# Last attention of a decoder kernel: turning the exponentials by DMA transposes in even rounds, and half by TensorE in odd rounds

## The chip, the cores and the metric

The kernel runs on one core of a Trainium2 chip. The metric is the device time of one execution in microseconds, as the median of several runs; lower is better. Five engines work side by side, each through its own queue in order: PE (TensorE, matmuls and transposes), DVE (VectorE), ACT (ScalarE), POOL (GpSimd) and SP (SyncE, which here issues nearly all DMAs). They wait for each other through semaphores.

## The reference

The reference is a decoder of two layers on x of 8 x 128 rows by 256 columns (1024 tokens), each step of the form `x = x + step(layernorm(x))`: an attention over each 128-token sequence with rotary parts, a cross-attention, a dense mixing step; then a gated linear scan, a cross-attention to all 1024 context rows, and a mixture of 64 experts with 4 chosen per token. The change lies in the second cross-attention alone:

```python
q = (x @ Wq + bq).reshape(1, B * N, H, hd)                # 1024 queries, 16 heads of 16
kv = (cond @ Wkv + bkv).reshape(1, -1, 2, H, hd)          # 1024 keys and values
q = _fq_sym(q * scale, axis=-1)                           # rounded to 8 bits and back
k = _fq_sym(k, axis=-1)
v = _fq_sym(v, axis=2)
attn = softmax(einsum('bhqd,bhkd->bhqk', q, k), axis=-1)
attn = _fq_unsigned(attn, axis=-1)                        # round(attn / s), s = max / 255
out = einsum('bhqk,bhkd->bhqd', attn, v)
return out @ Wp + bp
```

Since the scale s is the row's maximum over 255, the kernel writes round(255 * exp(score - max)) as an unsigned 16-bit integer and divides by the row's sum at the end.

## The kernel before, in words

The kernel is written by hand: each engine has one function, its instructions run in the order in which they are written, and semaphores named by `S("...")` order them across engines. The stage of the change runs N = 128 rounds, n = 16 t + h for query tile t (8 tiles of 128 queries) and head h (16). In a round:

- PE (`e_scores`, recorded at line 494, the helper for matmuls) computes the scores of 128 queries against 1024 keys as two matmuls of 128x512 into a pair of PSUM banks. Three pairs, banks 0 to 5, are used in turn, so the scores of n+3 wait for the exponential of n (`E_u`).
- DVE (`e_max`, line 1698) takes the maximum of each row over 1024 columns. POOL (line 470) makes of it the bias of the exponential.
- ACT (line 1271) computes the exponential into `e_u[n % 4]`, 128x1024 16-bit integers, and the row sum. Four buffers (NU = 4): it waits until round n-4 has been read, by PE (`E_uTP`) and by the DMA (`E_uD0` to `E_uD3`).
- The product with the values needs the exponentials with keys on the partitions, so the tile is turned, in eight blocks of 128x128. Blocks 4 to 7 go by one DMA transpose that SP issues (line 373), from `e_u` to `e_uT`. Blocks 0 to 3 go through PE (`e_turn`, line 876) into a PSUM bank, and are carried from there to `e_uT` by `e_turned`: by DVE in even rounds (line 331, from bank 6), by ACT in odd rounds (line 329, from bank 7).
- PE (`e_values`, line 494 again, eight matmuls of 128x16) multiplies the turned blocks with the values into `e_out`, which lies in bank 6 behind the transposes' columns. It runs LAG = 3 rounds behind. After each eight rounds DVE divides by the row sums (`e_norm`, lines 1718 and 1704).

PE's order in round n is: values of n-3, transposes of n, scores of n+3. SP's is one loop over the 128 transposes; the loads of expert weights (line 367) stand behind it in the same queue, then the rest of the kernel's DMAs. After the stage come the output projection (lines 920 and 1731), the norm and the experts.

`turned_by(n)` gives the blocks that PE turns, first those that DVE carries, then those that ACT carries; `carried(scalar, n)` counts the rounds before n in which that engine carried something, and PE waits on that count before it writes the bank again and before the product.

Of the kernel before, what the change touches and what calls it, by code (L numbers as in the profile page):

```python
# [12 lines left out]
BF16 = mybir.dt.bfloat16  # L13
F16 = mybir.dt.float16
U16 = mybir.dt.uint16
U32 = mybir.dt.uint32
# [4 lines left out]
P = 128  # L21
NT = 8
# [50 lines left out]
def program(nc, x, ctx_in, w256, w64, wup, wfc, bcol, brow, cst, factors, experts, shdown, out):  # L73
    with ExitStack() as ctx:
# [5 lines left out]
        def S(name):  # L80

            if name not in sems:
                sems[name] = ctx.enter_context(nc.semaphore(name))
            return sems[name]
# [11 lines left out]
        idb = sb("idb", [P, P], BF16)  # L96
# [21 lines left out]
        def bank(i, n=1):  # L118
            return ps[:, i * BANK:(i + n) * BANK]
# [18 lines left out]
        def tok(t, n=1):  # L138
            return slice(t * P, (t + n) * P)
# [61 lines left out]
        NU = 4  # L201
# [3 lines left out]
        e_uT = take(NU * 1024, U16, "p (b k n) -> p b k n", b=NU, k=NT)  # L205
        e_q4 = take(4 * 1024, BF16, "p (b t h r d) -> p b t h r d", b=2, t=2, h=EH, r=4)
        e_u = e_q4.rearrange("p b t h r d -> p (b t h r d)").bitcast(U16).rearrange("p (b n) -> p b n", b=NU)
# [90 lines left out]
        block = ctx.enter_context(nc.Block())  # L298


        ON_PE = 4
        DMA_FROM = 0
        LAG = 3
        e_out = bank(6)[:, NT * P // 4:NT * P // 4 + 8 * ED]

        def turned_by(n):

            if n < DMA_FROM:
                return range(NT // 2), range(NT // 2, NT)
            return (range(0), range(ON_PE)) if n % 2 else (range(ON_PE), range(0))  # L310

        def carried(scalar, n):

            return sum(len(turned_by(m)[1 if scalar else 0]) > 0 for m in range(n))

        def e_turned(eng, n):

            scalar = eng is nc.scalar
            if len(turned_by(n)[1 if scalar else 0]) == 0:
                return  # L320
            eng.wait_ge(S("E_uTP"), 2 * n + 1 if scalar and n < DMA_FROM else 2 * n + 2)
            if n >= NU:
                eng.wait_ge(S("E_oP"), n - NU + 1)
            k = turned_by(n)[1 if scalar else 0]
            k = slice(k.start, k.stop)
            i = bank(7 if scalar else 6).bitcast(U32)[:, 0:P * (k.stop - k.start) // 2]
            o = e_uT[:, n % NU, k, :].rearrange("p k n -> p (k n)").bitcast(U32)
            if scalar:
                eng.activation(o, i, ACT.Copy).then_inc(S("E_uTs"), 1)  # L329
            else:  # L330
                eng.tensor_copy(o, i).then_inc(S("E_uT"), 1)  # L331
# [3 lines left out]
        def _(sp):  # L335
# [4 lines left out]
            n = W_COLS["bq"][0]  # L340
# [28 lines left out]
            for n in range(NT * EH):  # L369
                sp.wait_ge(S("E_u"), n + 1)  # L370
                if n >= NU:
                    sp.wait_ge(S("E_oP"), n - NU + 1)
                sp.dma_start_transpose(e_uT[:, n % NU, ON_PE:NT, :],
                                       e_u[:, n % NU, ON_PE * P:]).then_inc(S(f"E_uD{n % NU}"), 16)

            sp.wait_ge(S("E_wp"), 2)
            load(0, 5)
# [114 lines left out]
        def _(pe):  # L492
# [374 lines left out]
                i.then_inc(S("E_S"), 1)  # L867

            def e_turn(n):
                pe.wait_ge(S("E_u"), n + 1)  # L870
                if n >= 1:
                    pe.wait_ge(S("E_uTs"), carried(True, n))
                    pe.wait_ge(S("E_uT"), carried(False, n))
                for ks, b in zip(turned_by(n)[::-1], (7, 6)):
                    for k in ks:
                        i = pe.transpose(bank(b).bitcast(BF16)[:, tok(k - ks[0])],  # L876
                                         e_u[:, n % NU, tok(k)].bitcast(BF16), idb[:])
                    if len(ks):
                        i.then_inc(S("E_uTP"), 1 if n < DMA_FROM else 2)

            def e_values(n):
                t, h = n // EH, n % EH
                pe.wait_ge(S("E_uTs"), carried(True, min(n + LAG, N)))
                pe.wait_ge(S("E_uT"), carried(False, min(n + LAG, N)))
                if n >= DMA_FROM:
                    pe.wait_ge(S(f"E_uD{n % NU}"), 16 * ((n - DMA_FROM) // NU + 1))
                if n % 8 == 0 and n > 0:
                    pe.wait_ge(S("E_o"), n // 8)
                for k in range(NT):
                    i = mm(e_out[:, ED * (h % 8):ED * (h % 8) + ED], e_uT[:, n % NU, k, :].bitcast(F16),  # L890
                           e_v[:, k, ED * h:ED * h + ED], k == 0, k == NT - 1)
                i.then_inc(S("E_oP"), 1)

            N = NT * EH
# [192 lines left out]
        def _(act):  # L1087
# [176 lines left out]
            for n in range(NT * EH):  # L1264
                t, h = n // EH, n % EH
                act.wait_ge(S("E_bi"), n + 1)
                if n >= NU:
                    act.wait_ge(S("E_uTP"), 2 * (n - NU + 1))
                    if n >= DMA_FROM + NU:
                        act.wait_ge(S(f"E_uD{n % NU}"), 16 * ((n - DMA_FROM) // NU))  # L1270
                act.activation(e_u[:, n % NU, :], bank(2 * (n % 3), 2), ACT.Exp, bias=e_bi[:, n:n + 1],  # L1271
                               scale=e_sq[:, t, h:h + 1], accum_out=e_sum[:, n:n + 1]).then_inc(S("E_u"), 1)
                if n >= 1:
                    e_turned(act, n - 1)
# [684 lines left out]
```

## Time and profile before

| | us |
|---|---|
| median of 3 runs | 680.24 (676.97 to 683.29) |
| the profiled execution's own time | 676.77 |
| its span, first to last instruction | 675.0 |
| last attention, from the first to past the last transpose issued | 333.9 to 516.1 |

The mean granted clock of TensorE is 0.953 over the span. To read the rows further on: one execution was recorded by the hardware profiler. Times are microseconds from the start of the span, unless marked ns; busy time is the time in which an engine works on an instruction, and instructions that issue a DMA are not counted in it. PE stands for matmuls, PEld for the loads of their stationary operand, SPq for the queue of SP. L373 is line 373 of the kernel. `ar` is the one large on-chip array in which nearly all buffers lie, `ps` is PSUM, `idb` the identity matrix. In a timeline, neighbouring instructions of one kind are merged into a row with their count, from the start of the first to the end of the last.

### The profile page before, as it was taken

How to read it: one execution, taken by the hardware profiler on the slowest of the kernel's cores; microseconds unless marked ns; L12 is line 12 of the kernel's file. 1: busy time of each engine (PE TensorE's matmuls, PEld its weight loads, DVE VectorE, ACT ScalarE, POOL GpSimd, SP SyncE). 2: the span in 40 equal slices, each digit the busy share in tenths (PEclk: the TensorE clock that was granted, in tenths of full speed). 3: DMA queues.
4: the chain of work that ended last, by engine and by line, in shares of the span. 5: the costliest groups of instructions: out<-in, count | busy, mean ns of one | idle time of the engine just before them, and what ended most of it. 6: DMA issues, size and time to landing. Idle time of an engine off the chain costs nothing.

```text
span 675.0 us, 14526 instructions
## 1 busy us (share of the span) xinstructions
PE 546.4 (81%) x5621; PEld 340.4 (50%) x5621; DVE 488.6 (72%) x967; ACT 384.5 (57%) x720; POOL 132.5 (20%) x212
## 2 busy tenths in 40 slices
PE   3977889979799688967567777677776879899997
PEld 3333556646677464566333333334334744465555
DVE  4283554476668878788899999999994697654454
ACT  2235457725766474357699999999995332211110
POOL 1051123006100571003011111111110014311100
PEclk9998899999899988989699999999997899899999
DMA  6700000030000000000055455555566882799931
GB/s 219 262 1 1 1 1 1 2 124 2 1 3 3 2 0 1 0 1 1 16 91 92 95 95 90 92 95 95 96 95 182 299 321 85 299 376 407 418 157 63
DMA packets 84099, 70.67 MB, mean 105 GB/s; under 512 B 74048, under 2 KB 78656, under 8 KB 79552
## 3 DMA queue, kind: packets, MB, share of 16 engines
q1 hardware_dynamic: 83264, 67.12, 33.8%
q0 software_dynamic: 768, 2.62, 1.3%
q8 instruction: 46, 0.75, 0.5%
q14 instruction: 21, 0.17, 0.1%
HBM read 50.58 MB, written 2.36 MB: 78 GB/s over the span
## 4 chain that ended last, share of the span: by engine, by line
PE 50%; DVE 18%; issue 12%; ACT 9%; DMA 5%; POOL 4%; SPq 0%; ACTq 0%; DVEq 0%; POOLq 0%
PE ps L494 40%; ACT ar L1271 5%; DMA ar<-ar 4%; DVE ar L1698 3%; PE ps L502 3%; PE ps L589 2%; PE ps L876 2%; ACT ar L1089 2%; ACT ar L329 1%; POOL ar L415 1%; DMA ar<-in_ctx 1%; DVE ar L331 1%; DVE ar L1419 1%; PE ps L727 1%; PE ps L1000 1%
## 5 line engine op out<-in xcount | busy, mean ns | idle before, releaser
L494 PE MATMUL ps<-ar 128*128 128x16 f16 (+11 forms) x3932 | 330.2, 289 | 73.6 <-ACT ar L329 32.1
L494 PEld LDWEIGHTS ps<-ar 128*128 128x128 f16 (+5 forms) x3932 | 182.0, 126 | 194.9 <-issue 101.2
L1698 DVE TENSOR_REDUCE ar<-ps 128x1 f32<-128x1024 f32 x128 | 154.0, 1222 | 6.3 <-PE ps L494 4.7
L1271 ACT ACTIVATE ar<-ps,ar 128x1024 uint16<-128x1024 f32 x128 | 153.5, 1201 | 7.5 <-DMA ar<-ar 2.6
L1089 ACT ACTIVATE ar<-ps 128x512 f32<-128x512 f32 (+3 forms) x88 | 49.9, 604 | 38.4 <-PE ps L947 10.6
L470 POOL TENSOR_SCALAR ar<-ar 128x1 f32<-128x1 f32 x128 | 33.9, 265 | 170.7 <-DVE ar L1698 170.7
L1135 ACT ACTIVATE ar<-ps,ar 128x128 f32<-128x128 f32 x128 | 34.7, 382 | 39.7 <-DVE ar L1445 39.7
L876 PE MATMUL ps<-idb,ar 128*128 128x128 bf16 x512 | 49.8, 220 | 1.5 <-ACT ar L1271 1.5
L1445 DVE TENSOR_REDUCE ar<-ps 128x8 f32<-128x1024 f32 x16 | 19.6, 1225 | 40.6 <-PE ps L494 40.6
L1089 ACT ACTIVATE ar<-ps,pw 128x256 f32<-128x256 f32 x16 | 7.6, 473 | 60.7 <-PE ps L494 60.7
L486 POOL DMA_INDIRECT ar<-h_dram,toki x16 | 22.9, 1434 | 83.2 <-DVE pw L1833 56.8
L1200 ACT ACTIVATE ar<-ps 128x1024 f32<-128x1024 f32 x32 | 31.0, 1020 | 14.2 <-PE ps L494 14.2
L494 PE MATMUL ps<-hT,W 128*128 128x512 f32 (+1 forms) x80 | 35.6, 599 | 0.0
L1782 DVE COPY ar<-ps 128x256 f32<-128x256 f32 x16 | 6.8, 424 | 37.7 <-PE ps L947 37.7
L415 POOL TENSOR_TENSOR ar<-ar 128x512 f32<-128x512 f32 x16 | 20.3, 1270 | 67.2 <-DVE ar L1419 67.1
L876 PEld LDWEIGHTS ps<-idb,ar 128*128 128x128 bf16 x512 | 30.1, 97 | 3.8 <-ACT ar L1271 3.8
L494 PE MATMUL ps<-W,hT 128*128 128x256 f32 (+2 forms) x128 | 30.0, 383 | 0.0
L502 PE MATMUL ps<-cs,hrow 128*128 128x128 f32 x96 | 18.2, 370 | 11.4 <-DVE hrow L1350 8.5
L331 DVE COPY ar<-ps 128x256 uint32<-128x256 uint32 x64 | 26.2, 409 | 1.4 <-PE ps L876 1.4
L1419 DVE SCALAR_TENSOR_TENSOR ar<-ps,ar 128x512 f32<-128x512 f32 x32 | 22.1, 744 | 4.3 <-PE ps L494 3.9
L1271 ACT ACTIVATION_READ_ACCUMULATOR ar<-ps,ar 128x1 f32 x128 | 24.7, 193 | 0.0
L589 PE MATMUL ps<-cs,ar 128*128 128x128 f32 x128 | 18.0, 286 | 8.1 <-issue 6.4
(193 smaller groups left out, 757.2 us busy)
## 6 DMA issues: line engine op xcount, KB each, us to landing
ar<-in_experts SPq DMA_DIRECT2D x23, 1152.0 KB, 8.7
W<-in_experts SPq DMA_DIRECT2D x6, 1152.0 KB, 9.0
ctx_place<-in_experts SPq DMA_DIRECT2D x3, 1152.0 KB, 11.9
W<-in_w SPq DMA_DIRECT2D x1, 3264.0 KB, 11.4
ar<-in_factors SPq DMA_DIRECT2D x1, 2048.0 KB, 8.1
ar<-ar SPq DMA_TRANSPOSE x128, 2.4
xs<-in_x SPq DMA_DIRECT2D x1, 1024.0 KB, 5.5
ar<-in_ctx SPq DMA_DIRECT2D x1, 1024.0 KB, 8.4
```

Of the source, the lines that this page charges most:

```text
L331: eng.tensor_copy(o, i).then_inc(S("E_uT"), 1)
L470: pool.tensor_scalar(e_bi[:, n:n + 1], e_nm[:, n:n + 1], e_sq[:, t, h:h + 1], LN255, ALU.mult, ALU.add).then_inc(S("E_bi"), 1)
L494: return pe.matmul(o, l, r, start=start, stop=stop, **kw)
L502: i = pe.transpose(bank(first + 2 * c + k)[:, tok(t % 4)], src[:, t, k * P:(k + 1) * P], ident)
L589: i = pe.transpose(bank(g % 2)[:, tok(j)], a_p[:, b % 2, 4 * g + j, :], ident)
L876: i = pe.transpose(bank(b).bitcast(BF16)[:, tok(k - ks[0])], e_u[:, n % NU, tok(k)].bitcast(BF16), idb[:])
L1089: return act.activation(o, i, ACT.Copy, scale=scale).then_inc(S(n), 1)
L1135: i = act.activation(a_p[:, b % 2, h, :], bank(4 + g)[:, tok(j)], ACT.Exp, bias=a_nm[:, b, h:h + 1])
L1200: act.activation(b_e[:, n % 4, :, :], bank(2 * (n % 3), 2).rearrange("p (h n) -> p h n", h=8), ACT.Exp, scale=BD ** -0.5).then_inc(S("B_e" ...
L1271: act.activation(e_u[:, n % NU, :], bank(2 * (n % 3), 2), ACT.Exp, bias=e_bi[:, n:n + 1], scale=e_sq[:, t, h:h + 1], accum_out=e_sum[:, n: ...
L1419: dve.scalar_tensor_tensor(rows4(a_rt[:, p % 2, s, :]), rows4(bank(first + s)), a_qb[:, s, p % 8:p % 8 + 1], a_tb[:, tok(s)].unsqueeze(1). ...
L1698: dve.tensor_reduce(e_nm[:, n:n + 1], bank(2 * (n % 3), 2), AX.X, ALU.max, negate=True).then_inc(S("E_nm"), 1)
```

## The change

Even rounds are turned wholly by the DMA transpose, now of eight blocks (128x8x128). Odd rounds keep their two halves: blocks 0 to 3 through PE, blocks 4 to 7 by a DMA transpose of four blocks. The PSUM bank for PE's transposes is 7 in all cases. Its carries alternate: DVE carries in rounds with n % 4 = 1, ACT in rounds with n % 4 = 3. PE signals `E_uTP` once per round in which it turns, so the waits on it count `turned(n)` = n // 2 such rounds. The product of round n now waits for the carries up to its own round; before, it waited for those up to round n+2.

```diff
--- before.py
+++ after.py
@@ -298,33 +298,32 @@
         block = ctx.enter_context(nc.Block())
 
 
-        ON_PE = 4
-        DMA_FROM = 0
+        HALF = 4
         LAG = 3
         e_out = bank(6)[:, NT * P // 4:NT * P // 4 + 8 * ED]
 
-        def turned_by(n):
-
-            if n < DMA_FROM:
-                return range(NT // 2), range(NT // 2, NT)
-            return (range(0), range(ON_PE)) if n % 2 else (range(ON_PE), range(0))
+        def on_pe(n):
+
+            return range(HALF) if n % 2 else range(0)
+
+        def turned(n):
+
+            return n // 2
 
         def carried(scalar, n):
 
-            return sum(len(turned_by(m)[1 if scalar else 0]) > 0 for m in range(n))
+            return sum(m % 4 == (3 if scalar else 1) for m in range(n))
 
         def e_turned(eng, n):
 
             scalar = eng is nc.scalar
-            if len(turned_by(n)[1 if scalar else 0]) == 0:
+            if n % 4 != (3 if scalar else 1):
                 return
-            eng.wait_ge(S("E_uTP"), 2 * n + 1 if scalar and n < DMA_FROM else 2 * n + 2)
+            eng.wait_ge(S("E_uTP"), turned(n + 1))
             if n >= NU:
                 eng.wait_ge(S("E_oP"), n - NU + 1)
-            k = turned_by(n)[1 if scalar else 0]
-            k = slice(k.start, k.stop)
-            i = bank(7 if scalar else 6).bitcast(U32)[:, 0:P * (k.stop - k.start) // 2]
-            o = e_uT[:, n % NU, k, :].rearrange("p k n -> p (k n)").bitcast(U32)
+            i = bank(7).bitcast(U32)[:, 0:P * HALF // 2]
+            o = e_uT[:, n % NU, 0:HALF, :].rearrange("p k n -> p (k n)").bitcast(U32)
             if scalar:
                 eng.activation(o, i, ACT.Copy).then_inc(S("E_uTs"), 1)
             else:
@@ -370,8 +369,9 @@
                 sp.wait_ge(S("E_u"), n + 1)
                 if n >= NU:
                     sp.wait_ge(S("E_oP"), n - NU + 1)
-                sp.dma_start_transpose(e_uT[:, n % NU, ON_PE:NT, :],
-                                       e_u[:, n % NU, ON_PE * P:]).then_inc(S(f"E_uD{n % NU}"), 16)
+                k = len(on_pe(n))
+                sp.dma_start_transpose(e_uT[:, n % NU, k:NT, :],
+                                       e_u[:, n % NU, k * P:]).then_inc(S(f"E_uD{n % NU}"), 16)
 
             sp.wait_ge(S("E_wp"), 2)
             load(0, 5)
@@ -867,23 +867,21 @@
                 i.then_inc(S("E_S"), 1)
 
             def e_turn(n):
+                if len(on_pe(n)) == 0:
+                    return
                 pe.wait_ge(S("E_u"), n + 1)
-                if n >= 1:
-                    pe.wait_ge(S("E_uTs"), carried(True, n))
-                    pe.wait_ge(S("E_uT"), carried(False, n))
-                for ks, b in zip(turned_by(n)[::-1], (7, 6)):
-                    for k in ks:
-                        i = pe.transpose(bank(b).bitcast(BF16)[:, tok(k - ks[0])],
-                                         e_u[:, n % NU, tok(k)].bitcast(BF16), idb[:])
-                    if len(ks):
-                        i.then_inc(S("E_uTP"), 1 if n < DMA_FROM else 2)
+                pe.wait_ge(S("E_uTs"), carried(True, n))
+                pe.wait_ge(S("E_uT"), carried(False, n))
+                for k in on_pe(n):
+                    i = pe.transpose(bank(7).bitcast(BF16)[:, tok(k)],
+                                     e_u[:, n % NU, tok(k)].bitcast(BF16), idb[:])
+                i.then_inc(S("E_uTP"), 1)
 
             def e_values(n):
                 t, h = n // EH, n % EH
-                pe.wait_ge(S("E_uTs"), carried(True, min(n + LAG, N)))
-                pe.wait_ge(S("E_uT"), carried(False, min(n + LAG, N)))
-                if n >= DMA_FROM:
-                    pe.wait_ge(S(f"E_uD{n % NU}"), 16 * ((n - DMA_FROM) // NU + 1))
+                pe.wait_ge(S("E_uTs"), carried(True, n + 1))
+                pe.wait_ge(S("E_uT"), carried(False, n + 1))
+                pe.wait_ge(S(f"E_uD{n % NU}"), 16 * (n // NU + 1))
                 if n % 8 == 0 and n > 0:
                     pe.wait_ge(S("E_o"), n // 8)
                 for k in range(NT):
@@ -1265,9 +1263,8 @@
                 t, h = n // EH, n % EH
                 act.wait_ge(S("E_bi"), n + 1)
                 if n >= NU:
-                    act.wait_ge(S("E_uTP"), 2 * (n - NU + 1))
-                    if n >= DMA_FROM + NU:
-                        act.wait_ge(S(f"E_uD{n % NU}"), 16 * ((n - DMA_FROM) // NU))
+                    act.wait_ge(S("E_uTP"), turned(n - NU + 1))
+                    act.wait_ge(S(f"E_uD{n % NU}"), 16 * (n // NU))
                 act.activation(e_u[:, n % NU, :], bank(2 * (n % 3), 2), ACT.Exp, bias=e_bi[:, n:n + 1],
                                scale=e_sq[:, t, h:h + 1], accum_out=e_sum[:, n:n + 1]).then_inc(S("E_u"), 1)
                 if n >= 1:
```

On SP's queue the place is the start of the loop of transposes; the names behind "waits" are semaphores, and 128x4x128 is the output. Before, rounds 0 to 127 and the first expert loads:

```order
L373 DMA_TRANSPOSE ar<-ar 128x4x128 [waits E_v,E_u,E_q4T,E_k4T]
L373 DMA_TRANSPOSE ar<-ar 128x4x128 [waits E_u] x3
L373 DMA_TRANSPOSE ar<-ar 128x4x128 [waits E_oP,E_u] x124
L367 DMA ar<-in_experts 128x2304 [waits E_wp]
L367 DMA ar<-in_experts 128x2304 x4
```

And now rounds 0 to 5 of the loop:

```order
L373 DMA_TRANSPOSE ar<-ar 128x8x128 [waits E_v,E_u,E_q4T,E_k4T]
L373 DMA_TRANSPOSE ar<-ar 128x4x128 [waits E_u]
L373 DMA_TRANSPOSE ar<-ar 128x8x128 [waits E_u]
L373 DMA_TRANSPOSE ar<-ar 128x4x128 [waits E_u]
L373 DMA_TRANSPOSE ar<-ar 128x8x128 [waits E_oP,E_u]
L373 DMA_TRANSPOSE ar<-ar 128x4x128 [waits E_oP,E_u]
```

The number of transposes and what each waits for stay; every second one is twice as large. 

On ACT the place is rounds 0 to 5, where 128x1024 is the exponential (line 1271 before, 1268 now) and 128x256 the carry in 32-bit words (line 329 before, 328 now). Before:

```order
L1271 ACTIVATE ar<-ps,ar 128x1024 [waits E_bi] x3
L329 ACTIVATE ar<-ps 128x256 [waits E_uTP]
L1271 ACTIVATE ar<-ps,ar 128x1024 [waits E_bi]
L1271 ACTIVATE ar<-ps,ar 128x1024 [waits E_uD0,E_uTP,E_bi]
L329 ACTIVATE ar<-ps 128x256 [waits E_uTP]
L1271 ACTIVATE ar<-ps,ar 128x1024 [waits E_uD1,E_uTP,E_bi]
L1271 ACTIVATE ar<-ps,ar 128x1024 [waits E_uD2,E_uTP,E_bi]
```

And now:

```order
L1268 ACTIVATE ar<-ps,ar 128x1024 [waits E_bi] x4
L1268 ACTIVATE ar<-ps,ar 128x1024 [waits E_uD0,E_uTP,E_bi]
L328 ACTIVATE ar<-ps 128x256 [waits E_uTP]
L1268 ACTIVATE ar<-ps,ar 128x1024 [waits E_uD1,E_uTP,E_bi]
L1268 ACTIVATE ar<-ps,ar 128x1024 [waits E_uD2,E_uTP,E_bi]
L1268 ACTIVATE ar<-ps,ar 128x1024 [waits E_uD3,E_uTP,E_bi]
```

ACT carries after every fourth exponential instead of after every second. DVE's queue changes in the same way.

## Rows read from the trace of the kernel before

**Rows 1.** The page: busy time, share of the span and instructions of each engine.

```profile
span 675.0 us, 14526 instructions
PE 546.4 (81%) x5621; PEld 340.4 (50%) x5621; DVE 488.6 (72%) x967; ACT 384.5 (57%) x720; POOL 132.5 (20%) x212
```

**Rows 2.** Windows: busy us (instructions) of each engine, granted clock, DMA share, GB/s.

```profile
core 0: us, PE busy (x) PEld busy (x) DVE busy (x) ACT busy (x) POOL busy (x), PEclk, DMA share, GB/s
340.00:360.00 20.00, 14.35 (x200) 7.66 (x201) 19.43 (x24) 19.30 (x36) 3.70 (x14) 1.00 0.59 89
...
440.00:460.00 20.00, 14.50 (x204) 7.84 (x205) 19.78 (x26) 19.55 (x36) 3.71 (x14) 1.00 0.55 94
480.00:500.00 20.00, 14.80 (x209) 8.11 (x210) 19.82 (x26) 19.67 (x37) 3.70 (x14) 1.00 0.55 100
320.00:340.00 20.00, 11.32 (x81) 6.12 (x82) 16.60 (x25) 13.48 (x20) 1.58 (x6) 0.66 0.12 25
```

**Rows 3.** Groups by shape in 345 to 505: busy, mean ns, idle before, releasers.

```profile
L1698 DVE TENSOR_REDUCE ar<-ps 128x1 f32<-128x1024 f32 x113 | 136.1, 1222 | 4.1 <-PE ps L494 2.7
L1271 ACT ACTIVATE ar<-ps,ar 128x1024 uint16<-128x1024 f32 x112 | 134.3, 1201 | 5.1 <-DMA ar<-ar 2.6 <-POOL ar L470 0.3
...
L470 POOL TENSOR_SCALAR ar<-ar 128x1 f32<-128x1 f32 x113 | 29.9, 265 | 131.5 <-DVE ar L1698 131.5
...
L331 DVE COPY ar<-ps 128x256 uint32<-128x256 uint32 x56 | 22.9, 409 | 0.0
...
L329 ACT ACTIVATE ar<-ps 128x256 uint32<-128x256 uint32 x57 | 21.3, 374 | 0.0
```

**Rows 4.** SP's queue: timeline of 330 to 520 and from 510, source view of line 373.

```profile
333.93 182.11 SPq L373 DMA_TRANSPOSE ar<-ar  x128
516.10 3.26 SPq L367 DMA_DIRECT2D ar<-in_experts  x5
...
509.50 6.55 SPq L373 DMA_TRANSPOSE ar<-ar  x5
...
L373 SPq DMA_TRANSPOSE ar<-ar x128: 1188/1219/2465, 333.9 to 514.9; - x128
...
DMA to landing us min/median/max: 2.4/2.4/4.4
```

**Rows 5.** Waits in 345 to 505: who waited for whom, us, times, longest.

```profile
PE ps L494 <- ACT ar L329: 28.1, 56, 0.7
...
PE ps L494 <- DMA ar<-ar: 4.0, 4, 1.3
...
ACT ar L1271 <- DMA ar<-ar: 2.6, 4, 0.9
```

**Rows 6.** Timeline of PE: first two rounds, low clock; then one round at 444.

```profile
333.90 0.61 PE L876 MATMUL ps<-idb,ar 128*128 128x128 bf16 x4 [1.48 <-ACT ar L1271]
334.30 1.06 PE L494 MATMUL ps<-ar 128*128 128x512 bf16 x2
...
444.17 0.34 PE L494 MATMUL ps<-ar 128*128 128x16 f16 x8 [0.39 <-issue]
...
444.37 0.38 PE L876 MATMUL ps<-idb,ar 128*128 128x128 bf16 x4
...
444.59 0.59 PE L494 MATMUL ps<-ar 128*128 128x512 bf16 x2
```

**Rows 7.** SP's timeline: plain copies of 192, 128 and 256 KB, and 2 MB.

```profile
19.49 0.36 SPq L355 DMA_DIRECT2D ar<-in_wup  x1
19.90 0.43 SPq L356 DMA_DIRECT2D ar<-in_wfc  x1
...
20.98 0.60 SPq L358 DMA_DIRECT2D shd<-in_shdown  x1
...
144.67 0.33 SPq L360 DMA_DIRECT2D ar<-in_factors  x1
```

**Rows 8.** DMA view of 445 to 448 (40 slices, tenths), then of 334 to 350.

```profile
DMA  0369999999510000001699999983100000004999
...
DMA packets 5441, 1.33 MB, mean 83 GB/s; under 512 B 5440, under 2 KB 5440, under 8 KB 5440
...
q1 hardware_dynamic: 5440, 1.31, 47.5%
...
ar<-ar SPq DMA_TRANSPOSE x11, 2.5
```

## The prediction

> **What bounds the kernel now.** I read the page first, then the windows of the stage that the change touches, the timeline of a few rounds, the waits, and last the queue of SP. The page gives 675.0 us of span, and no engine above 81% of it [rows 1], but that is a mean over stages. The stage of the change is the last attention: 128 rounds, each a score tile of 128x1024, its row maximum on DVE, its exponential on ACT, its transposition in eight blocks of 128x128, and the product with the values. In the windows of that stage DVE is busy 19.4 to 19.8 of 20 us and ACT 19.3 to 19.7, PE only 14.4 to 14.8, at full clock [rows 2]. So two engines look like the limit. Their work for two rounds is 2 x 1.22 + 0.41 = 2.85 us on DVE (maxima somewhat shorter where they follow each other) and 2 x 1.20 + 0.37 = 2.77 us on ACT [rows 3], and two rounds take about 2.8 us.
>
> The third limit is not in the table of busy times, since DMA issues are not counted as busy. The queue of SP shows its 128 DMA transposes merged into one piece that begins at 333.93 and lasts 182.11 us [rows 4]: 1.423 us each, the whole stage. One issue takes 1.19 to 1.22 us of SP's time, five in a row take 6.55 us, so 1.31 us from one to the next (0.09 us between them) [rows 4]. 128 x 1.31 = 167.7 us; the remaining 14.4 us are longer issues (up to 2.47 us [rows 4]) and short waits for an exponential. SP therefore has no room left: what an issue grows by, the stage grows by. That SP really runs late is seen in the waits: ACT's exponential and PE's products were ended by a DMA (2.6 and 4.0 us, 4 times each [rows 5]). A transpose lands 2.4 us after its issue begins [rows 4], though three rounds of 1.4 us lie between its exponential and its product.
>
> **The change part by part.** Before, every round n sends blocks 4 to 7 by one DMA transpose and blocks 0 to 3 through PE, carried out of PSUM by DVE (even n) or ACT (odd n). Now even rounds send all eight blocks by one DMA transpose of 128x8x128, and only odd rounds use PE, with the carry on DVE (n%4 = 1) or ACT (n%4 = 3).
>
> *Removed from DVE and ACT:* 32 carries each, 32 x 0.41 = 13.1 us and 32 x 0.37 = 12.0 us [rows 3]. Alone they would shorten the stage by 12 to 13 us (0.1 us per round, from about 1.40 to 1.30). This pays only if nothing else stays at 1.31 us or more per round.
>
> *Removed from PE:* 64 x 4 transposes. Four take 0.38 us at full clock [rows 6]. PE has a quarter of its time free, so nothing by itself.
>
> *Relaxed waits:* the value product of round n waited for all carries up to round n+2, since the transposes for DVE shared a PSUM bank with the product; that is what the rows name as PE's largest wait (28.1 us for ACT's carry [rows 5]). It now waits for its own carry. It was hidden behind ACT and DVE; worth 0 here.
>
> *Added to SP:* 64 issues grow from four blocks to eight; their number stays 128. The trace has no eight-block transpose, so I bound it. Low end: an issue costs the same whatever it moves, 1.22 us. For this end speaks that a plain copy of 2 MB is issued in 0.33 us, less than the 0.36 us of one of 192 KB [rows 7]. High end: all of it is per block, 2.44 us. Between them: a plain issue takes 0.33 to 0.43 us, 0.60 where it follows on others [rows 7]. I take 0.43 of the 1.22 us as what any DMA pays, and the other 0.79 us as what transposing adds (with 0.60 it is 0.62, and the eight-block issue 1.84). The bytes do not explain it (these 128 KB are fewer than the 2 MB). The four blocks also leave as a burst: the DMA digits are above half for some 0.8 us of every 1.31 us [rows 8], and a window with 11 issues, the packets of the last one beyond its end, has 5,440 packets under 512 B, so 544 for each transpose [rows 8]. 544 is 32 groups of 17, so the transpose is handed out in many pieces, and I take the 0.79 us as the price of these pieces and let it double: 0.43 + 2 x 0.79 = 2.01 us. That is nearer to the high end; the similar length of the burst (0.8 us) points the same way.
>
> The Trainium skill ("DMA: Bandwidth & Descriptors", section "Why a DMA increments its semaphore by 16 and not by 1") gives, for chips before the newest, 262,144 sequencer cycles for an SBUF-to-SBUF transpose of 8,192 tiles, one push per tile; that is 32 cycles a tile. With SP's sequencer at 1.2 GHz ("Advanced Engine Details and Errata", "Clock Domains") and, as an estimate, one tile for each of the 32 groups, four more blocks would cost 0.85 us instead of my 0.79, and the sum below would be 4 us higher. No row here shows it directly.
>
> *Sum for SP:* 64 x 0.79 = 50.6 us on top of the 182.1. The short waits for an exponential go, since ACT and DVE run ahead then: of the 14.4 us I take 2.4 off, by the look of how few issues are not back to back. The stage grows by 48 us. The longer issues stay, at one in eight or so; if they come with packets rather than with instructions there are half as many again, up to +6, which goes into the range.
>
> *What else could be late, and is not:* SP now gives a pair of rounds 2.01 + 1.22 + 2 x 0.09 + 0.19 (the long issues) = 3.60 us, 1.80 per round. DVE and ACT need 1.3. A round whose eight blocks land late (2.4 + 0.79 + one more burst of 0.8 = 4.0 us at the most) holds up exp(n+4) and the product of n, but SP comes round to n+4 only after 7.2 us, and 4.0 + 1.2 of exponential is under that. PE, in order, does product, transposes, then scores of n+3: from the landing of n, product 0.34 and scores 0.59 [rows 6], maximum 1.22, POOL 0.26, exponential 1.20 [rows 3], with some 1.0 us of hand-over and a carry, is 4.6; with 4.0 that is 8.6 us for six rounds, and SP takes 10.8. So SP alone sets the pace, and the gain on DVE and ACT is lost. The 12 us freed there turn into waiting for SP.
>
> *After the stage:* the expert loads are queued on SP behind the last transpose [rows 4] and slide by the same 48 us with all that needs them. The tail is unchanged.
>
> The profiled execution took 676.8 us (675.0 of span); 676.8 + 48 = 724.8. The median of the runs is 3.4 us above it, so the runs should lie between 725 and 728. I say 726.
>
> **The rivals.**
> (a) *Issue time does not depend on size.* For it: the plain copies [rows 7]. The Trainium skill says that transposing DMAs are as fast as regular ones ("Advanced Engine Details and Errata", "X-Bar Transpose (TRN2)"). Against it: a transposing issue of 128 KB holds SP 1.22 us, three times as long as a plain one, so it is not treated alike. Then SP's 1.31 us plus the long issues still hold: 182.1 - 2.4, so 674 to 678, no difference. This rival ends not slower; it decides if the eight-block issue stays below about 1.3 us.
> (b) *As (a), and the long issues vanish behind the slack that DVE and ACT gain.* The pace falls to 1.31 per round: 182.1 - 167.7 = 14 us less, 662 to 666. Against it: these issues follow back to back, and nothing in SP's own stream changes.
> (c) *Whole issue time is per block*, 2.44 us: 64 x 1.22 = 78, less 2.4: 752 to 756.
> (d) *TensorE falls to its lower clock.* Its work per round falls from 1.03 us (14.50 us in 14.1 rounds [rows 2]) to 0.84, in a round of 1.8 us: 47% busy instead of 73%. In the first rounds the clock was low (granted 0.66 in 320 to 340, PE busy 57% [rows 2]) and two score matmuls took 1.06 us, four transposes 0.61 [rows 6]. At that level a round costs PE 1.06 + 0.30 + 0.70 (product doubled) = 2.06 us, above SP's 1.80, +0.26 x 128 = 33 us at most: up to 758. Against it: at 2.06 PE would be busy without a pause, as where it is fast now.
>
> **How the numbers follow.** Forecast (part of the issue grows with the blocks) 0.72, with 712 to 742 as its own range (issue 1.8 to 2.2 us, long issues constant or with packets). (a) 0.12, (b) 0.03, (c) 0.08, (d) 0.05. The range 700 to 756 takes in (c) and most of (d), and leaves out (a) and (b), 0.15, and a little above. About 1% is what a measurement of this kernel tells from no change. Faster by over 1%: (b), 0.03. Within 1%: (a), 0.12. Slower: the rest, 0.85.
>
> **What would show it.** The source view of the transposes in the new profile has two groups of durations, near 1.22 and near 2.0 us; SP's queue is one unbroken piece of about 230 us; DVE and ACT fall to some 75 to 80% busy in the stage, ACT waiting for DMA or for POOL behind it; the value products idle until a DMA. Wrong: issues all near 1.22 us; gaps in SP's queue with DVE or ACT near 100%; a granted clock under 1.0 in the stage; or the added time lying after the stage.

## The result and the profile after

| | us |
|---|---|
| kernel before, median of 12 runs in this comparison | 680.27 (676.58 to 683.96) |
| changed kernel, median of 12 runs | 684.71 (683.47 to 688.51) |
| ratio, changed to before | 1.0072, 95% interval 1.0045 to 1.0098 |
| span of the profiled execution, changed kernel | 685.2 |

The change costs 0.7%, some 4 to 5 us. The forecast was 46 us slower, with a range from 700 to 756. The time lies outside it.

The source view of the transposes in the changed kernel, the answer to [rows 4], and SP's queue:

```profile
L373 SPq DMA_TRANSPOSE ar<-ar x128: 1188/1232/2387, 337.3 to 525.9; - x128
...
  PE ps L494: 22.9, 29
  ACT ar L1268: 10.1, 11
...
DMA to landing us min/median/max: 2.4/3.2/5.2
...
337.32 189.80 SPq L373 DMA_TRANSPOSE ar<-ar  x128
```

The median issue is 1.23 us, although half of the transposes are twice as large: the issue hardly grew. What grew is the landing, the time from the start of an issue until the data have arrived: from 2.4 to 3.2 us in the median. Taken apart by round, the records give a median of 3.3 us for the eight-block transposes and 2.5 for those of four. With it grew what PE and ACT wait for a DMA.

The stage, from the first to the last issue, takes 188.6 us (337.3 to 525.9) instead of 181.0 (333.9 to 514.9). The merged row of SP's queue hides where that time went. The 128 issues last 167.6 us in all, against 167.7 before; the usual gap between two is 0.093 us in both, and what the gaps hold beyond that rose from 2.6 to 10.3 us. So SP did not work longer in this stage, it stood still more often.

The windows of the changed kernel beside [rows 2], single ones and then the whole stage; the last line is the whole stage of the kernel before:

```profile
400.00:420.00 20.00, 13.91 (x164) 8.56 (x166) 17.66 (x22) 17.28 (x30) 3.65 (x14) 0.83 0.81 133
440.00:460.00 20.00, 14.71 (x150) 8.04 (x149) 16.48 (x19) 16.72 (x30) 3.36 (x13) 0.66 0.87 128
...
337.00:527.00 190.00, 134.06 (x1490) 76.26 (x1514) 165.31 (x189) 166.25 (x288) 33.35 (x126) 0.81 0.82 133
...
334.00:516.00 182.00, 130.59 (x1765) 69.53 (x1765) 174.88 (x221) 175.40 (x318) 33.33 (x126) 0.99 0.54 93
```

DVE and ACT are busy 87% of the stage, before 96%: they have less to do and wait more. The DMA engines are busy 82% instead of 54%. The granted clock fell from 0.99 to 0.81.

The waits of the changed kernel in 345 to 505, beside [rows 5]:

```profile
PE ps L494 <- DMA ar<-ar: 18.6, 23, 2.0
DVE ar L1695 <- PE ps L494: 17.3, 20, 1.9
...
ACT ar L1268 <- DMA ar<-ar: 9.4, 10, 1.4
ACT ar L1268 <- POOL ar L470: 9.3, 20, 0.7
```

The matmuls' wait for ACT's carry (28.1 us before) is gone (the loads of their stationary operand still wait 9.6 us for it, before 55.5), and PE's wait for a DMA grew from 4.0 to 18.6 us, DVE's wait for PE's scores from 2.7 to 17.3 us. One such stall, from the timeline of the changed kernel, with the source view of 361.6 to 362.0 (the transpose issued at 360.80) and the DMA view of 361.6 to 364.2:

```profile
DMA to landing us min/median/max: 4.9/4.9/4.9
...
DMA  0000003899999999999999999999999000000000
...
q8 instruction: 1, 0.02, 2.9%
```

```profile
363.42 0.61 PE L494 MATMUL ps<-ar 128*128 128x512 bf16 x2 [0.17 <-ACT ar L1268]
...
365.80 1.20 ACT L1268 ACTIVATE ar<-ps,ar 128x1024 uint16<-128x1024 f32 x1 [1.25 <-DMA ar<-ar]
...
365.94 0.36 PE L494 MATMUL ps<-ar 128*128 128x16 f16 x8 [1.91 <-DMA ar<-ar]
366.15 0.59 PE L876 MATMUL ps<-idb,ar 128*128 128x128 bf16 x4
...
367.63 1.23 DVE L1695 TENSOR_REDUCE ar<-ps 128x1 f32<-128x1024 f32 x1 [1.74 <-PE ps L494]
```

The eight-block burst takes some 1.5 us, an instruction fetch (a packet of the queue q8, which the profile calls instruction) falls into it, and the transpose lands 4.9 us after the start of its issue: in the records its last packets take up to 1.7 us each. ACT may not overwrite the buffer that the DMA still reads, PE stands with its product three rounds on, and the scores that stand behind the product in PE's queue reach DVE 1.7 us late.

### The profile page after: what moved, and what is told of

It reads as the page before. It is cut to its first block, busy times and chain, and to the rows that moved or that the text cites. A ratio compares the mean times of both kernels' runs of the same rounds, so it can differ in the third digit from the quotient of the medians.

```text
span 685.2 us, 13800 instructions
## 1 busy us (share of the span) xinstructions
PE 551.4 (80%) x5340; PEld 347.1 (51%) x5365; DVE 479.4 (70%) x935; ACT 374.8 (55%) x688; POOL 132.5 (19%) x212
## 4 chain that ended last, share of the span: by engine, by line
PE 52%; DVE 16%; issue 11%; DMA 10%; ACT 7%; POOL 3%; SPq 1%; ACTq 0%; DVEq 0%; POOLq 0%
PE ps L494 41%; DMA ar<-ar 8%; ACT ar L1268 3%; PE ps L502 2%; DVE ar L1695 2%; PE ps L876 2%; PE ps L589 2%; ACT ar L1087 2%; DVE ar L1416 2%; DMA ar<-in_ctx 1%; PE ps L727 1%; DVE st L1333 1%; PE ps L998 1%; DVE ar L1489 1%; POOL xs L451 1%
## 5 line engine op out<-in xcount | busy, mean ns | idle before, releaser
L494 PE MATMUL ps<-ar 128*128 128x16 f16 (+12 forms) x3907 | 330.0, 295 | 68.1 <-DMA ar<-ar 22.9
L494 PEld LDWEIGHTS ps<-ar 128*128 128x128 f16 (+5 forms) x3932 | 192.5, 128 | 185.5 <-issue 113.2
L1695 DVE TENSOR_REDUCE ar<-ps 128x1 f32<-128x1024 f32 x128 | 152.3, 1219 | 23.1 <-PE ps L494 21.6
L876 PE MATMUL ps<-idb,ar 128*128 128x128 bf16 x256 | 31.0, 258 | 10.6 <-ACT ar L1268 10.5
L415 POOL TENSOR_TENSOR ar<-ar 128x512 f32<-128x512 f32 x16 | 20.3, 1271 | 68.1 <-DVE ar L1416 67.8
L876 PEld LDWEIGHTS ps<-idb,ar 128*128 128x128 bf16 x256 | 18.0, 111 | 14.3 <-ACT ar L1268 13.9
L494 PEld LDWEIGHTS ps<-hT,W 128*128 128x128 f32 (+1 forms) x80 | 14.8, 190 | 19.1 <-issue 18.9
```

Source lines behind the costliest of these rows:

```text
L494: return pe.matmul(o, l, r, start=start, stop=stop, **kw)
L876: i = pe.transpose(bank(7).bitcast(BF16)[:, tok(k)], e_u[:, n % NU, tok(k)].bitcast(BF16), idb[:])
L1695: dve.tensor_reduce(e_nm[:, n:n + 1], bank(2 * (n % 3), 2), AX.X, ALU.max, negate=True).then_inc(S("E_nm"), 1)
```

## The experiments

The issue of 1.26 us shows that the forecast's price was wrong. What was left to explain was why the kernel became slower at all, although DVE and ACT had less to do. Three theories were held against each other. Theory 1: the lower clock costs the time. Theory 2: the late landing does, since four buffers hide three rounds only. Theory 3: SP's queue sets the pace, as before the change, so the carries that are gone cannot pay. Each run was compared with the kernel before on the same chip. The stage is read from the one execution that was profiled, whose time lies between 3.5 us below its kernel's median (the kernel before, whose stage is 181.0 us) and 4.6 us above it (old_waits), so stages that differ by 2 or 3 us are not told apart by this column alone; the ratios are.

| run | median us | ratio to before (95%) | stage us (first to last issue) |
|---|---|---|---|
| changed kernel | 684.71 | 1.0072 (1.0045 to 1.0098) | 188.6 |
| pe_load | 685.32 | 1.0065 (1.0038 to 1.0091) | 186.9 |
| small_even | 677.78 | 0.9933 (0.9898 to 0.9968) | 179.0 |
| pe_load_small_even | 678.49 | 0.9953 (0.9924 to 0.9982) | 178.8 |
| alternate | 689.50 | 1.0128 (1.0072 to 1.0185) | 188.8 |
| five_buffers | 676.01 | 0.9935 (0.9897 to 0.9974) | 179.8 |
| before_five | 678.18 | 0.9966 (0.9940 to 0.9991) | 180.4 |
| plain_copy | 672.14 | 0.9870 (0.9818 to 0.9922) | 175.5 |
| two_even | 678.32 (one run) | | 179.1 |
| old_waits | 687.76 | 1.0101 (1.0066 to 1.0135) | 191.4 |
| scores_first | 698.70 | 1.0270 (1.0231 to 1.0310) | 200.1 |
| five_first | 684.08 | 1.0039 (1.0014 to 1.0064) | 184.3 |
| alternate_five | 685.38 | 1.0076 (1.0045 to 1.0106) | 187.3 |

### What an issue costs by size

```diff
-                k = len(on_pe(n))
+                k = HALF if n % 2 else 6
...
-                    i = mm(..., e_uT[:, n % NU, k, :].bitcast(F16),
+                    i = mm(..., e_uT[:, n % NU, k if n % 2 else 6 + k % 2, :].bitcast(F16),
```

> The changed kernel with the DMA transposes of even rounds cut to two blocks (128x2x128; their products use keys 768 to 1023 four times and leave out the others). Measures what an issue costs by size: if it is a fixed price, the two-block issues take 1.19 to 1.22 us like those of four and 1.26 like those of eight; if part goes by blocks below some size, they are shorter, down to 0.82 us by the forecast's split (0.43 + 0.5 x 0.79). The landing then comes at 2.0 us instead of 2.4, as the burst is 0.19 us per block.

The source view of the run:

```profile
L373 SPq DMA_TRANSPOSE ar<-ar x128: 1167/1202/2192, 333.9 to 513.0; - x128
```

Taken apart by the parity of the round, the records of this run give a median of 1.197 us for two blocks and 1.217 us for four; those of the changed kernel give 1.260 us for eight. From two to eight blocks the issue grows by 0.06 us, 0.01 us per block. The forecast had put 0.20 us on each. The landing of two blocks, expected at 2.0 us, came at 2.3: this part missed.

The packets show what the forecast's doubling overlooked. In the run alternate further down, which sends eight blocks at a time, 63 issues left 66,528 packets:

```profile
q1 hardware_dynamic: 66528, 16.52, 54.3%
...
ar<-ar SPq DMA_TRANSPOSE x63, 3.0
```

That is 1,056 each, or 32 groups of 33, where four blocks made 32 groups of 17 [rows 8]. In the records both sizes have 32 packets of 4 bytes, and only those of 256 bytes double, from 512 to 1,024. The number of groups did not grow with the blocks.

### Whether SP's issues set the pace

```diff
-                sp.dma_start_transpose(e_uT[:, n % NU, k:NT, :],
-                                       e_u[:, n % NU, k * P:]).then_inc(S(f"E_uD{n % NU}"), 16)
+                sp.dma_start(e_uT[:, n % NU, k:NT, :].rearrange("p k n -> p (k n)"),
+                             e_u[:, n % NU, k * P:]).then_inc(S(f"E_uD{n % NU}"), 16)
```

> The changed kernel with a plain DMA copy of the same bytes in place of each DMA transpose (the blocks arrive unturned, so the products are of unturned blocks). If transposing makes the issue long (1.22 us against 0.33 to 0.60 for plain copies), SP is free two thirds of the time and the pace becomes that of DVE and ACT: 1.30 us per round, a stage of 166 to 170 us, the kernel at 663 to 668, so that the carries taken away pay at last. If SP's issues did not set the pace, the stage stays at 180 or more.

```profile
L373 SPq DMA_DIRECT2D ar<-ar x128: 464/465/542, 335.5 to 511.0; - x128
...
DMA to landing us min/median/max: 1.9/2.2/4.2
```

The issue falls to 0.465 us for the same bytes, so it is transposing that makes the issue long. The stage falls to 175.5 us, below the 179 to 181 of the runs further down that issue 128 transposes with room to land. These are four executions, and their interval overlaps those of small_even and five_buffers; the landing is earlier too (2.2 us in the median against 3.2). The queue itself says more plainly that SP holds the pace in those runs: the account is given with the fifth buffer below. The expectation of 166 to 170 us for the stage and 663 to 668 for the kernel missed: the kernel took 672.1, and at 1.38 us per round something else is next. What, was not separated.

### The landing and the clock

Small transposes in even rounds, everything else as changed:

```diff
-                k = len(on_pe(n))
+                k = HALF
...
-                    i = mm(..., e_uT[:, n % NU, k, :].bitcast(F16),
+                    i = mm(..., e_uT[:, n % NU, k if n % 2 else HALF + k % HALF, :].bitcast(F16),
```

> The changed kernel with the DMA transposes of even rounds cut to four blocks; their products use keys 512 to 1023 twice and leave out keys 0 to 511. Carries, PE work and the count of issues stay as changed. Theory 2 (late landing of eight blocks): the landing falls to 2.4 us, the waits on a DMA go below 5 us, the kernel is 4 to 7 us faster than the changed one. Theory 1 (clock): the time stays within 2 us of the changed kernel, the clock stays low. Theory 3 (SP's issues, 1.31 us from one to the next and a long one in every eight or nine, set the pace whatever moves): not under 179 us for the stage in any case, so the carries taken away bring nothing even here.

```profile
L373 SPq DMA_TRANSPOSE ar<-ar x128: 1188/1218/2279, 336.1 to 515.1; - x128
...
DMA to landing us min/median/max: 2.4/2.4/4.6
...
PE ps L494 <- DMA ar<-ar: 7.5, 8, 1.4
```

The landing is back at 2.4 us, PE's wait for a DMA falls from 18.6 to 7.5 us (below 5 was expected), and the run is 6.9 us faster than the changed kernel in the medians, 1.4% by the two ratios: as theory 2 said. The granted clock rose only from 0.82 to 0.87 over 345 to 505. But the transposes also move fewer bytes, and the clock is not quite the same, so this run alone does not settle the cause. The next one lifts the clock, by loading PE:

```diff
                 if len(on_pe(n)) == 0:
+                    pe.wait_ge(S("E_u"), n + 1)
+                    for k in range(HALF):
+                        pe.transpose(bank(2 * (n % 3)).bitcast(BF16)[:, tok(k)], idb[:], idb[:])
                     return
```

> The changed kernel with four PE transposes of the identity added in each even round, which nobody reads: PE has the work of the kernel before again, all else is as changed. Theory 1 (the granted clock, 0.66 to 0.91 in the stage of the changed kernel against 1.00 before, costs the added time): the clock in 340 to 520 comes back near 1.00, the idle of the value products on a DMA (18.6 us) shrinks, and the stage falls from 188.6 us (first to last transpose issued) to 181 or less, the kernel to about 677 to 680. Theory 2 (the eight-block transposes land later, 3.2 us in the median against 2.4, and that stalls PE whatever its clock): clock up, time stays at 684 to 687.

Windows and waits of pe_load:

```profile
335.00:523.00 188.00, 135.42 (x1770) 83.48 (x1770) 166.26 (x189) 167.67 (x288) 33.61 (x127) 0.96 0.80 134
...
PE ps L494 <- DMA ar<-ar: 21.9, 18, 1.9
...
ACT ar L1271 <- DMA ar<-ar: 11.3, 13, 1.5
```

The clock comes back to 0.96 over the stage, the waits for a DMA do not shrink, and the time stays at 685.3. With the PE work and nearly the clock of the kernel before, the changed kernel is as slow as without them, so theory 1 falls as the cause. Here the clock rose with the work that PE was given, although the stalls stayed. The added transposes stand ahead of the scores, so a small gain by the clock may be eaten by them, and this execution had more late landings than that of the changed kernel (35 over 4.0 us against 17); a gain of a few us is not excluded by this run, but by the fifth buffer below, which leaves the clock low.

> Both edits together: PE loaded with four unread transposes in even rounds, and even rounds sending four blocks only (keys 512 to 1023 used twice). What is left of the change is that every second carry is gone. If SP's issues alone set the pace (theory 3), the stage takes 179 to 181 us, the same as before the change, although DVE and ACT have 12 us less each to do. If DVE and ACT had bounded the kernel before, it falls to about 168 us and the kernel to 667.

Both edits together give a stage of 178.8 us, as small_even alone. With the landing (2.4 us) and nearly the clock (0.99 over 345 to 505) of the kernel before, 64 carries fewer (25 us of work on two engines) bring 0.5%, some 3 us, and not the 12 us of the other branch. DVE and ACT, 96% busy, had not bounded the kernel before by themselves.

### A fifth buffer

```diff
-        NU = 4
+        NU = 5
...
-        e_u = e_q4.rearrange("p b t h r d -> p (b t h r d)").bitcast(U16).rearrange("p (b n) -> p b n", b=NU)
+        take((NU - 4) * 512)
+        e_u = ar[:, place[0] - NU * 512:place[0]].bitcast(U16).rearrange("p (b n) -> p b n", b=NU)
...
-        LAG = 3
+        LAG = 4
```

> The changed kernel with five buffers of exponentials instead of four and the products four rounds behind instead of three; all else as changed. Theory 2 (the eight-block transposes land 0.8 us later, 3.2 us, and with a long issue ahead of them up to 5.2 us, more than three rounds hide): the waits on a DMA at PE and ACT (18.6 and 9.4 us in 345 to 505) go to near zero, the stage falls from 188.6 us to what SP's queue takes, 128 x 1.335 + 11 = 182, the kernel to 677 to 680. Rival (what is lost is bandwidth of the DMA engines, 0.84 busy, not the waiting): the stage stays at 186 or more, since a fifth buffer moves no fewer bytes.

The source view (the line moved by one), the window of the stage, SP's queue, and the waits in 345 to 505:

```profile
L374 SPq DMA_TRANSPOSE ar<-ar x128: 1189/1258/2811, 334.3 to 514.1; - x128
...
DMA to landing us min/median/max: 2.4/3.3/5.3
...
334.00:516.00 182.00, 123.96 (x1490) 73.83 (x1514) 164.88 (x189) 166.01 (x288) 33.36 (x126) 0.88 0.85 140
...
334.34 181.02 SPq L374 DMA_TRANSPOSE ar<-ar  x128
...
PE ps L495 <- DMA ar<-ar: 8.9, 10, 1.9
```

The landings are as late as in the changed kernel, the DMA engines as busy (0.85), and the clock is still low (0.88). Only the time that may pass until a landing has grown, and the run is 8.7 us faster than the changed kernel, 0.65% faster than the kernel before. That is theory 2, against the rival of bandwidth and against the clock. The waits on a DMA did not go to near zero, as expected, but to 8.9 us at PE and 3.0 at ACT.

The rest is theory 3. In the records of this run the 128 issues last 168.2 us, and 127 gaps of 0.093 us make 11.8: 180.0 of the 181.0 us of SP's row. Only four gaps are longer than 0.15 us, against 37 in the changed kernel. SP's queue is full from end to end.

The same with the kernel before:

> The kernel before with five buffers and the products four rounds behind. Its waits on a DMA were 6.6 us in 345 to 505. If SP's queue sets its pace (179.4 of the 180.9 us of the stage are issues and the 0.09 us between them), the gain is at most 1.5 us: time within 0.4% of the kernel before. If late landings cost it more than the waits show, it is 4 us or more faster.

678.18 us, 0.3% faster, stage 180.4 us: the small gain that was expected, so most of the 8.7 us is particular to the changed kernel and its late landings. Whether the change is better than this, once both have five buffers, is not shown: their intervals overlap.

### The relaxed waits

```diff
-                pe.wait_ge(S("E_uTs"), carried(True, n + 1))
-                pe.wait_ge(S("E_uT"), carried(False, n + 1))
+                pe.wait_ge(S("E_uTs"), carried(True, min(n + LAG, N)))
+                pe.wait_ge(S("E_uT"), carried(False, min(n + LAG, N)))
```

> The changed kernel with the old waits of the value product (for the carries of all rounds up to n+2 instead of up to n): the one part of the change that the forecast called worth nothing, undone. Forecast: carries of odd rounds n+1 or n+2 end well before the product could run, so the time stays within 2 us of the changed kernel (684.7). Rival: it was the relaxed waits that kept the change near the kernel before, and this is 3 us or more slower than the changed kernel.

687.76 us, 3.1 us above the changed kernel, so the forecast of at most 2 us missed by the medians, but the two ratios' intervals overlap. The matmuls' wait for ACT's carry is back:

```profile
PE ps L494 <- ACT ar L328: 14.3, 19, 1.1
```

The relaxed waits may be worth up to 3 us here; the run does not settle it.

### Misses: the order on PE, and alternating rounds

```diff
-                e_turn(n)
                 if n + 3 < N:
                     e_scores(n + 3)
+                e_turn(n)
```

> The changed kernel with PE's order in a round turned: scores of n+3 ahead of the transposes of n. Chain theory (PE stands still for a late landing and then does product, transposes and scores in order, so DVE and ACT wait for the scores behind 0.38 us of transposes): the scores come 0.2 to 0.4 us earlier after each stall in odd rounds, the kernel is 1 to 3 us faster than the changed one. Buffer theory (four buffers hold the exponential back until a landing, whatever PE does first): within 1 us of the changed one, as only a fifth buffer helps.

698.7 us: 14 us slower, where either theory expected the same or a little faster. The waits of the run in 345 to 505 show what I had left out:

```profile
DVE ar L330 <- PE ps L876: 17.6, 25, 1.1
```

DVE's carry stands in its queue ahead of the next maximum. When the transposes come later, the carry comes later, and DVE stands still with the next maximum behind it. In the changed kernel this wait is 0.2 us.

> Five buffers, products four rounds behind, and scores ahead of the transposes. With five buffers the stage was 179.8 us, of which 180.0 are SP's issues with their 0.09 us gaps. If SP's queue is the limit there, nothing changes: 675 to 677, stage 179 to 180.5. If PE's chain still costs, it falls by 2 us or more.

684.08 us, 8 us slower than with five buffers and the old order. Five buffers do not save this order: the same wait is 12.7 us. The expectation missed.

The run alternate sends no DMA in odd rounds; PE turns all eight blocks there (HALF = 8, SP's loop in steps of 2, and no waits on a DMA in odd rounds):

```diff
-        HALF = 4
+        HALF = 8
...
-            for n in range(NT * EH):
+            for n in range(0, NT * EH, 2):
```

> Even rounds turned wholly by a DMA transpose of eight blocks, odd rounds wholly by PE (eight blocks, one bank), carried by DVE and ACT in turn, 512 words each. SP issues 64 transposes instead of 128, PE's work per pair of rounds is that of the kernel before. Theory 3 (SP's issues set the pace): SP is free half the time, the pace becomes that of DVE and ACT: (4 x 1.20 + about 0.65) / 4 = 1.36 us per round, a stage of 174 us, the kernel at 670 to 674, faster than both. If instead the late landing of eight blocks sets the pace, it stays at 680 or above. If the issue of a transpose costs by its blocks, the 64 issues would last 2 us or more each; the changed kernel says 1.26.

```profile
L373 SPq DMA_TRANSPOSE ar<-ar x64: 1232/1233/1504, 333.3 to 522.1; - x64
...
DMA to landing us min/median/max: 3.0/3.0/5.0
```

SP now works 64 x 1.23 = 79 us in a stage of 188.8: it is free, and yet the kernel is slower, 689.5, where 670 to 674 was expected. PE and ACT still wait for a DMA here (10.1 and 4.0 us in 345 to 505). So freeing SP is not enough; this version has another limit.

> Even rounds wholly by DMA, odd rounds wholly by PE, as in the run alternate, now with five buffers, scores ahead of the transposes, products four rounds behind, and ACT's carry one exponential later. SP issues 64 transposes. If the run alternate (stage 188.8 us) was held by PE's chain (eight transposes ahead of the scores, 0.62 us, and a carry of 0.6 to 0.7 us ahead of the next maximum), the stage falls to the pace of DVE: (4 x 1.19 + 0.69) / 4 = 1.36 us per round, 174 us, kernel at 669 to 673, the fastest so far. If it stays above 180 us, the chain is not what held it.

685.38 us, stage 187.3, where 669 to 673 and 174 were expected. Waits on a DMA are nearly gone, and PE waits for the exponential in almost every round:

```profile
PE ps L495 <- ACT ar L1271: 37.9, 95, 0.6
```

So neither SP nor landings hold this version. What is left is, by exclusion, the round trip of exponential, scores, maximum, bias and exponential, with a carry of twice the size in it; that is argued, not shown, and which link of it counts was not tested.

## Why the prediction was wrong

1. *SP is the queue that counts*: right for the kernel before. It had named a limit that the busy times do not show. In the records the issues (167.7 us) and 127 gaps of 0.093 us make 179.5 of the 182.1 us of SP's row, and no run with 128 DMA transposes has a stage under 178.8 us from the first to the last issue. That nearly all of the 12 us freed on DVE and ACT would be lost was right too: 64 carries fewer brought some 3 us. That SP alone would set the pace of the changed kernel was wrong: its queue stood still for 10.3 us beyond the usual gaps, against 2.6 before.
2. *The eight-block issue costs 2.01 us*: wrong, and this is the step that failed. It measured 1.26 us. The forecast took the difference between a transposing and a plain issue (0.79 us) as the price of the pieces in which a transpose is handed out, and let it double with the blocks. It hardly depends on the blocks: 1.20, 1.22 and 1.26 us for two, four and eight. 64 x 0.79 = 50.6 us of the sum becomes 64 x 0.04 = 2.6. The 32 groups of packets did not double either, so even a price per group would have stayed the same. The estimate that the prediction worked out from the Trainium skill ("DMA: Bandwidth & Descriptors", "Why a DMA increments its semaphore by 16 and not by 1", 32 cycles a tile), with one tile taken for each of the 32 groups, was 0.85 us for four more blocks; the run shows 0.04, and the measurement decides. The profile had held the rival's evidence, plain issues whose price does not follow their size [rows 7], and I gave it 0.12.
3. *Landings of up to 4.0 us are hidden*: wrong in this kernel. The longest landing took 5.2 us. At the forecast pace of 1.80 us a round three rounds are 5.4 us, and even that would have been hidden; at the real pace of 1.48 they are 4.5, and a landing with an instruction fetch in it took 4.9. The working tied this check to the wrong pace, so rival (a) was priced without it, at no difference. Its mechanism is what happened, plus these stalls: small_even and five_buffers, which take them away in two ways, are 6.9 and 8.7 us faster than the changed kernel. Less the gain of the missing carries, that is the 4 to 5 us above the kernel before.
4. *The clock falls* (rival (d)): it did, to 0.81 over the stage, but it cost little or nothing. Lifting it to 0.96 brought no gain that the runs can tell, and five_buffers, at 0.88, is faster than the kernel before.
5. *Nothing changes after the stage*: right. From the last issue to the end of the span it is 159.3 us, before 160.1. Of the 10.2 us between the two profiled spans 7.6 lie in the stage and 3.4 ahead of it, where the two kernels are the same.

## What to carry to other kernels

A queue that issues DMAs is an engine too: add up its issues and the gaps between them before believing the table of busy times. When a transfer is made larger, ask separately what its issue costs, what its burst costs, and how many rounds its landing may take at the pace that is expected under each rival, not only under the likeliest. Where late landings stall a loop, as in the changed kernel, one more buffer can be worth more than work taken from an engine that seems full: 8.7 us here, against some 3 for 64 carries fewer. In the kernel before, with few such stalls, it was worth 0.3%.

## What the runs showed of the hardware

- The issue of a DMA transpose between on-chip buffers holds SP for 1.20, 1.22 and 1.26 us for 128x2x128, 128x4x128 and 128x8x128 elements of two bytes; a plain copy of 128 and 256 KB between the same buffers 0.465 us. Typical landings: 2.4 us for four blocks; 3.0 us for eight with the queue half empty (alternate), 3.3 with it full (the changed kernel).
- Some issues take far longer, up to 2.47 us in the kernel before and 2.81 in five_buffers. In the stage of the kernel before there are 14 issues over 1.6 us in the records, and the DMA view of 334 to 515 shows 14 packets of the instruction queue q8 (0.23 MB). Each of the 14 long issues overlaps one of these packets, which last 0.9 to 1.6 us each:

```profile
q8 instruction: 14, 0.23, 0.6%
```

Landings show the same: of those over 4.0 us, all 6 in the kernel before and 16 of 17 in the changed kernel overlap a fetch. In alternate, where the queue stands empty between transposes, as many fetches in the stage, 14, leave no issue above 1.50 us, while the longest landing is 5.0. This would fit a fetch that delays transposes under way, with a delay that backs up to the issuing queue only when transposes follow each other closely. It is a coincidence in time; no run took fetches away.
